# The second projection: where VectorE and ScalarE place the three-part split of a batch

## The chip, the cores and the metric

The kernel runs on one core of one Trainium2 chip. The metric is the device time of one execution in microseconds (us). The median of the runs is compared. A profile is one further execution with the hardware profiler on; its span is the time from the first to the last recorded instruction.

## The reference, cut to what matters

A small transformer of four layers works on x of 8 batches x 256 rows x 256 columns:

```python
x = x + attn_a(layernorm(x))      # causal, rotary, 16 heads of 16
x = x + ffn(layernorm(x))         # 64 experts, 4 of them per row, and a shared part
x = x + attn_b(layernorm(x))      # plain softmax attention, 16 heads of 16
x = x + ffn(layernorm(x))
```

The change lies in the start of `attn_b`, the "second projection". There, for each batch, the rows of x are completed (the expert outputs of the feed-forward layer before are added), normalised, turned, and multiplied with the weights for q, k and v:

```python
mixed = x @ Wqkv.T                # q, k, v of 16 heads
attn = softmax(einsum('gqd,gkd->gqk', q, k) * norm)
ctx = einsum('gqk,gkd->gqd', attn, v)
```

## The kernel before

The work of one core is cut into 8 batches of 256 rows (two tiles of 128). Five engines run programs of their own and meet at semaphores. The loop `r` runs twice: r = 0 is `attn_a` and its feed-forward layer, r = 1 is `attn_b` and its own. All that follows is r = 1.

q and k are kept as three bfloat16 parts each, so that a product of the parts has float32 precision: the first part is the rounded value, the remainder `res` is the value minus the first part, the second part is the rounded remainder, and the last part is the remainder minus the second part. One instruction of each kind handles q and k of a whole batch (128 x 1024). ScalarE makes the first (`first_part`) and the second part (`second_part`), VectorE the remainder (`split_rest`, L1167) and the last part (`split_last`, L1172). The three parts lie in `pt[b % 2]`: two buffers, one for even and one for odd batches. The raw q and k lie in `qr[b % 2]`; there is one `res`.

For each batch b, in the order in which the data flow:

- GpSimd (POOL) gathers eight tiles of expert outputs (L538) into a ring of 16 buffers.
- VectorE adds them into x (`combine`, L1134, eight instructions), takes mean and variance (`batch_norm`), and after ScalarE's square root (L930) the scale and shift (`batch_scale`; its last instruction is L1159).
- ScalarE scales the rows (`normal_rows`, L934), TensorE turns them, ScalarE copies the turned x out of PSUM (`keep_x`, a copy of 128x512 at L874), and TensorE multiplies for q and k (L586) and for v (L606).
- ScalarE copies q and k (`keep_qk`, L946, two instructions) and v (`keep_v`, L874) out of PSUM, and makes the first part (128x1024, L874).
- The split goes on between VectorE and ScalarE, and then the three parts are stored to DRAM (`store_parts`, L356, eight DMAs issued by the sync engine, SP) and come back in another layout, as the operands of the scores (`load_stack`, L364, twelve DMAs per batch).

What sets the order around the change is written out by hand in each engine's program. ScalarE's order of batch b is: second part of b - 1, normal rows of b + 1, q and k of b, turned x of b + 1, first part of b, v of b. VectorE's turn b is: two combines of b, last part of b - 2, six combines of b, norm and scale of b, remainder of b - 1. `first_part` also waits until the store of the batch that used the same buffer has landed:

```python
act.wait_ge(*parts_stored[k](r, (n - (k if not isinstance(n, int) else n % 2)) * 64))
```

A store is 8 DMAs, each of which adds 16, so 64 per batch and two batches per buffer: batch n waits for all stores of its buffer up to batch n - 2. The sync queue takes its DMAs in this order, and a store waits for the last part of its batch:

```python
store_parts(0)
store_parts(1)
sp.wait_ge(cast_done.sem, 1)
for b in range(2):
    sp.wait_ge(*parts_stored[b](r, 128))
    load_stack(b)
for b in range(2, B):
    store_parts(b)
```

The loads of the other stacks come after all stores. `maximum(0, h)` (L1189) is the row maximum of head h of batch 0, the first work of the attention stage; VectorE does four of them between the last splits. POOL waits for the last part of all 8 batches (`p3_ready(r, B)`) before it fills the v tiles (L448, L449, L457), and it spreads the maxima (L462) after that; the attention's second products wait for these.

Of the kernel before, what the change touches and what calls it, by code (L numbers as in the profile page):

```python
# [27 lines left out]
B, S, D = 8, 256, 256  # L28
NT = B * S // P
TB = S // P  # L30
# [5 lines left out]
E, FF, K = 64, 64, 4  # L36
# [27 lines left out]
def pipeline(eng, items, depth, unroll, step):  # L64

    first = 2 * depth
    loops = (items - first) // unroll
    flags = lambda s: [0 <= s - d < items for d in range(depth + 1)]
    for s in range(first):
        step(s, s % unroll, flags(s))  # L70
    with eng.Fori(0, loops) as i:
        for j in range(unroll):
            step(i * unroll + (first + j), (first + j) % unroll, [True] * (depth + 1))
    for s in range(first + loops * unroll, items + depth):
        step(s, s % unroll, flags(s))
# [8 lines left out]
def build(nc, t):  # L84
    with ExitStack() as ctx:
# [240 lines left out]
        def score_bank(n):  # L326

            return ps[(0, 1, 5)[n % 3]]

        def causal(r):  # L330
            return r == 0
# [540 lines left out]
        def _(act):  # L872
            def copy(dst, src):
                return act.activation(dst, src, ACT.Copy)  # L874
# [6 lines left out]
            for r in range(2):  # L881
# [30 lines left out]
                def first_part(n, k, src):  # L912

                    act.wait_ge(*parts_stored[k](r, (n - (k if not isinstance(n, int) else n % 2)) * 64))
                    copy(pt[k][:, 0, :], src).then_inc(p1_ready.sem, 1)

                def second_part(n, k):

                    act.wait_ge(*res_ready(r, n + 1))
                    copy(pt[k][:, 1, :], res).then_inc(p2_ready.sem, 1)  # L920

                def mark_heads(i):

                    copy(ks[i][KR:KM, :, :], hot[KR:KM, :].rearrange("p (h o) -> p h o", o=1).broadcast_to([KM - KR, H, S])
                         ).then_inc(hot_ready.sem, 1)
# [11 lines left out]
                def keep_x(b):  # L937
                    act.wait_ge(*xT_done(r, b + 1))
                    act.wait_ge(*v_done(r, b))
                    copy(xt[:, :, :].rearrange("p c n -> p (c n)"), ps[0][:, :]).then_inc(xt_ready.sem, 1)  # L940
# [9 lines left out]
                def keep_v(b):  # L950
                    act.wait_ge(*v_done(r, b + 1))
                    copy(v_all[:, b * TB:b * TB + TB, :, :].rearrange("p t h d -> p (t h d)"), ps[3][:, :]).then_inc(v_out.sem, 1)
                if r == 0:
                    pipeline(act, B, 2, 2, project_step)
                    act.wait_ge(spread_done.sem, B)
                else:
                    mark_heads(0)
                    mark_heads(1)
                    normal_rows(0)
                    keep_x(0)  # L960
                    for b in range(B):
                        if b >= 1:
                            second_part(b - 1, (b - 1) % 2)
                        if b + 1 < B:
                            normal_rows(b + 1)
                        keep_qk(b)
                        if b + 1 < B:
                            keep_x(b + 1)
                        first_part(b, b % 2, qr[b % 2])
                        keep_v(b)  # L970
                    second_part(B - 1, 1)
                    mark_heads(2)

# [115 lines left out]
        def _(dve):  # L1089
# [15 lines left out]
            def settle():  # L1105

                dve.sem_inc(settled.sem, 1)
# [16 lines left out]
            def combine(run, b, i, terms=range(TB * K)):  # L1124

                for m in terms:
                    k, tt = m // TB, m % TB
                    dve.wait_ge(*g_in[i * TB * K + m](run, 16 * (b // 2 + 1) if isinstance(b, int) else (b - i + 2) * 8))
                    if k:
                        dve.wait_ge(*g_used(run, b * TB * K + (m - 1)))  # L1130
                        settle()
                    at = bass.ds(b * TB + tt, 1)
                    xr = X[:, at, :].rearrange("p a d -> p (a d)")
                    dve.scalar_tensor_tensor(out=xr, in0=gring[i * TB * K + m], scalar=comb[:, at, k:k + 1].rearrange("p a o -> p (a o)"),  # L1134
                                             in1=xr, op0=ALU.mult, op1=ALU.add).then_inc(g_used.sem, 1)

            def batch_norm(b):

                dve.wait_ge(*g_used(0, (b + 1) * TB * K))
                settle()  # L1140
                for tt in range(TB):
                    dve.bn_stats(bstats[:, tt, :], X[:, bass.ds(b * TB + tt, 1), :].rearrange("p a d -> p (a d)")).then_inc(bstat_done.sem, 1)
                dve.wait_ge(bstat_done.sem, (b + 1) * TB)
                settle()
                for tt in range(TB):
                    dve.bn_aggr(bmv[:, tt, :], bstats[:, tt, :]).then_inc(baggr_done.sem, 1)
                dve.wait_ge(baggr_done.sem, (b + 1) * TB)
                settle()
                dve.wait_ge(bsd_ready.sem, b)
                dve.tensor_scalar(bve[:, :], bmv[:, :, 1], EPS_LN, None, ALU.add).then_inc(bve_ready.sem, 1)  # L1150

            def batch_scale(b):

                dve.wait_ge(bsd_ready.sem, b + 1)
                dve.wait_ge(*xn_ready(1, b * TB))
                dve.reciprocal(brstd[:, :], bsd[:, :]).then_inc(brstd_ready.sem, 1)
                dve.wait_ge(brstd_ready.sem, 2 * b + 1)
                settle()
                dve.scalar_tensor_tensor(out=bshift[:, :], in0=bmv[:, :, 0], scalar=-1.0, in1=brstd[:, :],  # L1159
                                         op0=ALU.mult, op1=ALU.mult).then_inc(brstd_ready.sem, 1)  # L1160

            def split_rest(b):

                dve.wait_ge(*p1_ready(1, b + 1))
                dve.wait_ge(*p2_ready(1, b))
                dve.wait_ge(*p3_ready(1, b))
                dve.tensor_tensor(res, qr[b % 2], pt[b % 2][:, 0, :], ALU.subtract).then_inc(res_ready.sem, 1)  # L1167

            def split_last(b):

                dve.wait_ge(*p2_ready(1, b + 1))
                dve.tensor_tensor(pt[b % 2][:, 2, :], res, pt[b % 2][:, 1, :], ALU.subtract).then_inc(p3_ready.sem, 1)  # L1172

            for r in range(2):
# [5 lines left out]
                def maximum(b, h):  # L1180
                    bank = score_bank(b * H + h)
                    dve.wait_ge(*s1_done(r, b * H + h + 1))
                    if causal(r):
                        dve.wait_ge(*mx_ready(r, b * H + h - 1))
                        for tt in range(TB):
                            ins = dve.tensor_tensor_reduce(masked[:, h % 2, tt * P:tt * P + tt * P + P], bank[:, tt * P:tt * P + tt * P + P],  # L1186
                                                           hide[:, P - tt * P:2 * P], -1.0, 3.0e38, ALU.add, ALU.min, mx[:, tt, h:h + 1])
                    else:
                        ins = dve.tensor_reduce(mx[:, 0:TB, h], bank[:, :].rearrange("p (t n) -> p t n", t=TB), AX.X, ALU.max, negate=True)  # L1189
                    ins.then_inc(mx_ready.sem, 1)  # L1190
# [51 lines left out]
                if r == 0:  # L1242
                    pipeline(dve, B, 2, 2, project_step)
                else:
                    for b in range(B + 1):
                        if b < B:
                            combine(0, b, b % 2, range(0, 2))
                        if b >= 2:
                            split_last(b - 2)
                        if b < B:  # L1250
                            combine(0, b, b % 2, range(2, TB * K))
                            batch_norm(b)
                            batch_scale(b)
                        if b == B:
                            maximum(0, 0)
                            maximum(0, 1)
                        if b >= 1:
                            split_rest(b - 1)
                    maximum(0, 2)
                    maximum(0, 3)  # L1260
                    split_last(B - 1)
# [368 lines left out]
```

## Time and profile before

| | us |
|---|---|
| median of 3 runs | 1148.37 |
| lowest and highest run | 1146.1 and 1151.73 |
| profiled execution, its own time | 1150.27 |
| its span | 1148.7 |

The page gives TensorE (PE) 905.9 us of busy time, VectorE (DVE) 703.6, POOL 486.6 and ScalarE (ACT) 468.4. These are sums over stages with different limits. The second projection runs from about 532 to 658 us of the span. In the rows below a line of a timeline is: start in us, duration in us, engine, line, operation, output<-input, shapes, how many instructions are merged in it, and in square brackets how long the engine stood idle before it and what ended that. "SPq" is the sync engine issuing DMAs. A DMA's data land after it is issued.

### The profile page before, as it was taken

The page shows a single profiled execution, that of the slowest core. Times are in us where ns is not written, and L with a number is a line of the kernel's source. Part 1 is how long each engine was busy: PE and PEld are TensorE (multiplying, and loading weights), DVE is VectorE, ACT ScalarE, POOL GpSimd, SP SyncE. Part 2 cuts the span into 40 slices and gives each one's busy share as a digit, 9 for nine tenths or more (in the row PEclk, how much of TensorE's full clock was granted, in tenths as well). Part 3 has the DMA queues.
Part 4 walks back from the last instruction along what each step waited for, and adds up shares of the span by engine and source line. Part 5 has one row for each costly group of instructions (what it writes and reads, how often), then busy time and mean ns, then how long its engine had stood idle before and what let it go on. Part 6 is the DMA issues. An engine that isn't in the chain of part 4 may idle for free. (4 is left out here: it accounts for less than half of the span.)

```text
span 1148.7 us, 23646 instructions
## 1 busy us (share of the span) xinstructions
PE 905.9 (79%) x7450; PEld 685.6 (60%) x7450; DVE 703.6 (61%) x2253; ACT 468.4 (41%) x976; POOL 486.6 (42%) x555
## 2 busy tenths in 40 slices
PE   3996799997999897994675799997999898998000
PEld 2774477655888676883454455546778777786000
DVE  4667888844978543543564699954787743454333
ACT  1644466651211244655343578871211154554000
POOL 3100323216577532333774143323577732331775
PEclk9997699996989998998777799998889998999555
DMA  7194699919994599973487478704722598974443
GB/s 245 31 179 73 131 249 226 297 68 231 237 243 158 175 282 256 278 235 105 127 185 192 82 111 121 102 2 111 182 97 106 163 266 256 283 251 157 119 132 114
DMA packets 159017, 197.06 MB, mean 172 GB/s; under 512 B 17328, under 2 KB 137648, under 8 KB 155824
## 3 DMA queue, kind: packets, MB, share of 16 engines
q1 hardware_dynamic: 104000, 97.70, 39.0%
q0 software_dynamic: 22848, 68.18, 18.7%
q10 hardware_dynamic: 32048, 29.70, 8.4%
q8 instruction: 60, 0.98, 0.4%
q14 instruction: 61, 0.50, 0.1%
HBM read 132.86 MB, written 90.18 MB: 194 GB/s over the span
## 5 line engine op out<-in xcount | busy, mean ns | idle before, releaser
L874 ACT ACTIVATE tmp<-ps 128x256 f32<-128x256 f32 (+1 forms) x344 | 155.3, 478 | 106.3 <-PE ps L827 35.5
L997 ACT ACTIVATE tmp<-ps 128x384 f32<-128x384 f32 (+1 forms) x256 | 134.7, 544 | 56.3 <-PE ps L640 33.6
L499 POOL DMA_INDIRECT xd<-big,slot x128 | 129.2, 1009 | 63.7 <-issue 37.8
L538 POOL DMA_INDIRECT big<-yd,slot x128 | 125.5, 980 | 42.7 <-issue 26.5
L462 POOL COPY arena<-negmax 24x2048 bf16<-24x2048 bf16 x32 | 60.5, 1891 | 148.8 <-ACT negmax L874 120.9
L559 PE MATMUL ps<-arena 96*128 96x256 bf16 (+1 forms) x512 | 98.5, 280 | 10.9 <-DVE tmp L1186 4.7
L1134 DVE SCALAR_TENSOR_TENSOR X<-big,comb,X 128x256 f32<-128x256 f32 x128 | 59.1, 483 | 72.4 <-DMA big<-yd,slot 72.3
L637 PE MATMUL ps<-arena 120*128 120x256 bf16 (+1 forms) x512 | 101.1, 265 | 0.6 <-ACT tmp L997 0.2
L1530 DVE SCALAR_TENSOR_TENSOR tmp<-tmp,ps 128x128 f32<-128x128 f32 x128 | 36.8, 288 | 100.6 <-ACT tmp L1065 100.3
L1540 DVE COPY tmp<-ps 128x256 f32<-128x256 f32 x128 | 54.0, 425 | 55.3 <-PE ps L856 41.8
L1189 DVE TENSOR_REDUCE tmp<-ps 128x2 f32<-128x512 f32 x128 | 81.7, 684 | 8.0 <-PE ps L559 8.0
L586 PE MATMUL ps<-xt,weights 128*128 128x256 f32 x256 | 79.0, 476 | 9.4 <-ACT xt L874 9.0
L1186 DVE CUSTOM_DVE_ANT_0 masked<-ps,hide 128x128 bf16<-128x128 f32 (+1 forms) x256 | 75.9, 352 | 13.4 <-PE ps L559 13.3
L827 PE MATMUL ps<-ident,big 128*128 128x128 f32 x512 | 70.9, 281 | 14.4 <-ACT tmp L874 10.8
L1036 ACT ACTIVATE tmp<-ps 128x512 f32<-128x512 f32 x32 | 19.1, 597 | 153.6 <-PE ps L784 153.6
L515 POOL DMA_DIRECT2D yd<-tmp x64 | 25.7, 402 | 127.7 <-DVE tmp L1540 66.2
L586 PEld LDWEIGHTS ps<-xt,weights 128*128 128x128 f32 x256 | 61.2, 245 | 27.6 <-ACT xt L874 16.2
L559 PEld LDWEIGHTS ps<-arena 96*128 96x128 bf16 x512 | 38.6, 101 | 61.7 <-issue 25.9
L652 PE MATMUL ps<-tmp 128*32 128x256 f32 (+1 forms) x1024 | 74.6, 364 | 0.1
L827 PEld LDWEIGHTS ps<-ident,big 128*128 128x128 f32 x512 | 55.3, 142 | 27.2 <-issue 22.0
L784 PE MATMUL ps<-big,swg 128*128 128x256 f32 x256 | 68.2, 414 | 2.1 <-DVE tmp L1474 2.1
L844 PE MATMUL ps<-tmp,spill 128*64 128x128 f32 x1024 | 68.5, 277 | 0.0
(184 smaller groups left out, 1847.7 us busy)
## 6 DMA issues: line engine op xcount, KB each, us to landing
big<-xd POOLq DMA_DIRECT2D x128, 256.0 KB, 4.8
arena<-parts SPq DMA_DIRECT2D x192, 128.0 KB, 5.9
xd<-zero SPq DMA_DIRECT2D x8, 2048.0 KB, 12.6
spill<-in_we SPq DMA_DIRECT2D x128, 128.0 KB
yd<-tmp POOLq DMA_DIRECT2D x64, 256.0 KB, 3.2
yd<-tmp ACTq DMA_DIRECT2D x64, 256.0 KB, 3.3
arena<-in_we SPq DMA_DIRECT2D x8, 1024.0 KB, 8.7
yd<-zero SPq DMA_DIRECT2D x8, 1024.0 KB, 23.1
```

Of the source, the lines that this page charges most:

```text
L499: pool.indirect_dma_start(xd[:, :], bass.IndirectOffsetOnAxis(ap=slot[:, i, k:k + 1], axis=0), xn_all[:, i, :], None).then_inc(scattered.s ...
L538: pool.indirect_dma_start(gring[n % GRING], None, yd[:, :], bass.IndirectOffsetOnAxis(ap=slot[:, b * TB + m % TB, m // TB:m // TB + 1], ax ...
L559: mm = pe.matmul(bank[:, at:at + keys], qs[i][0:KR, h, tt * P:(tt + 1) * P], ks[i][0:KR, h, 0:keys], start=True, stop=True)
L586: mm = pe.matmul(ps[1 + side][:, j * S:(j + 1) * S], wqk[r][:, c, col:col + P], xt[:, c, :], start=(c == 0), stop=(c == KC - 1))
L637: mm = pe.matmul(bank[:, kb * S:kb * S + S - q0], ks[i][0:KM, h, kb * P:(kb + 1) * P], qs[i][0:KM, h, q0:S], start=True, stop=not causal(r))
L652: mm = pe.matmul(ps[4][32 * j:32 * j + VW, g % 2 * S + q0:g % 2 * S + S], vb[b % 3][:, kb, h, :], prob[h % 8][:, kb * S:kb * S + S - q0], ...
L827: mm = pe.transpose(ps[s % 2][:, c * 2 * P + tt * P:c * 2 * P + tt * P + P], xpair[s % XRING][:, tt, c * P:(c + 1) * P], ident[:, :])
L844: mm = pe.matmul(ps[2 + j % 2][FF * tt:FF * tt + FF, part * P:(part + 1) * P], w[:, tt, c * 2 * FF + part * FF:c * 2 * FF + part * FF + FF ...
L874: return act.activation(dst, src, ACT.Copy)
L997: act.activation(prob[h % 8][:, 0:n], ps[2 + h % 2][:, 0:n], ACT.Exp).then_inc(exp_ready.sem, 1)
L1186: ins = dve.tensor_tensor_reduce(masked[:, h % 2, tt * P:tt * P + tt * P + P], bank[:, tt * P:tt * P + tt * P + P], hide[:, P - tt * P:2 * ...
L1189: ins = dve.tensor_reduce(mx[:, 0:TB, h], bank[:, :].rearrange("p (t n) -> p t n", t=TB), AX.X, ALU.max, negate=True)
```

## The change

VectorE's part of the loop takes the remainder of batch b - 2 (not b - 1) at the end of turn b, and the last part of batch b - 3 (not b - 2) after the first two combines of turn b. What is then left over after the eighth turn is written out behind the loop. ScalarE takes the second part of batch b - 2 (not b - 1) at the start of its order of batch b, and copies v ahead of the first part, not behind it. No instruction is added or taken away, and the programs of SP, POOL and TensorE stay as they are.

```diff
@@ -959,15 +959,16 @@
                     normal_rows(0)
                     keep_x(0)
                     for b in range(B):
-                        if b >= 1:
-                            second_part(b - 1, (b - 1) % 2)
+                        if b >= 2:
+                            second_part(b - 2, b % 2)
                         if b + 1 < B:
                             normal_rows(b + 1)
                         keep_qk(b)
                         if b + 1 < B:
                             keep_x(b + 1)
+                        keep_v(b)
                         first_part(b, b % 2, qr[b % 2])
-                        keep_v(b)
+                    second_part(B - 2, 0)
                     second_part(B - 1, 1)
                     mark_heads(2)
 
@@ -1242,20 +1243,21 @@
                 if r == 0:
                     pipeline(dve, B, 2, 2, project_step)
                 else:
-                    for b in range(B + 1):
-                        if b < B:
-                            combine(0, b, b % 2, range(0, 2))
+                    for b in range(B):
+                        combine(0, b, b % 2, range(0, 2))
+                        if b >= 3:
+                            split_last(b - 3)
+                        combine(0, b, b % 2, range(2, TB * K))
+                        batch_norm(b)
+                        batch_scale(b)
                         if b >= 2:
-                            split_last(b - 2)
-                        if b < B:
-                            combine(0, b, b % 2, range(2, TB * K))
-                            batch_norm(b)
-                            batch_scale(b)
-                        if b == B:
-                            maximum(0, 0)
-                            maximum(0, 1)
-                        if b >= 1:
-                            split_rest(b - 1)
+                            split_rest(b - 2)
+                    split_last(B - 3)
+                    split_rest(B - 2)
+                    maximum(0, 0)
+                    maximum(0, 1)
+                    split_last(B - 2)
+                    split_rest(B - 1)
                     maximum(0, 2)
                     maximum(0, 3)
                     split_last(B - 1)
```

## Rows read from the trace of the kernel before

**Rows 1.** The page, its first line.
```profile
span 1148.7 us, 23646 instructions
```

**Rows 2.** The chain that ended last, stage's end: start, us, what.
```profile
649.26 1.13 DVE tmp L1167
...
651.60 1.15 DVE tmp L1172
```

**Rows 3.** Timeline of one turn, ScalarE and VectorE.
```profile
570.86 0.16 DVE L1159 SCALAR_TENSOR_TENSOR bshift<-bmv,brstd 128x2 f32<-128x2 f32 x1 [0.15 <-DVE brstd L1156]
...
571.06 1.09 ACT L934 ACTIVATE xn<-X,bshift,brstd 128x256 f32<-128x256 f32 x2 [0.55 <-DVE bshift L1159]
...
572.05 1.06 ACT L946 ACTIVATE tmp<-ps 128x512 f32<-128x512 f32 x2
...
573.40 0.60 ACT L874 ACTIVATE xt<-ps 128x512 f32<-128x512 f32 x1 [0.29 <-ACT tmp L946]
573.89 1.05 ACT L874 ACTIVATE tmp<-tmp 128x1024 bf16<-128x1024 f32 x1
...
574.84 0.59 ACT L874 ACTIVATE big<-ps 128x512 f32<-128x512 f32 x1
574.98 1.23 DVE L1167 TENSOR_TENSOR tmp<-tmp 128x1024 f32<-128x1024 f32 x1 [3.96 <-ACT tmp L874]
...
576.23 1.06 ACT L874 ACTIVATE tmp<-tmp 128x1024 bf16<-128x1024 f32 x1 [0.80 <-DVE tmp L1167]
...
577.32 1.25 DVE L1172 TENSOR_TENSOR tmp<-tmp 128x1024 bf16<-128x1024 f32 x1 [0.33 <-ACT tmp L874]
...
583.21 0.16 DVE L1159 SCALAR_TENSOR_TENSOR bshift<-bmv,brstd 128x2 f32<-128x2 f32 x1 [0.15 <-DVE brstd L1156]
```

**Rows 4.** Timeline of VectorE, ends of the scaling of batches 0 and 1.
```profile
548.61 0.16 DVE L1159 SCALAR_TENSOR_TENSOR bshift<-bmv,brstd 128x2 f32<-128x2 f32 x1 [0.15 <-DVE brstd L1156]
...
558.76 0.16 DVE L1159 SCALAR_TENSOR_TENSOR bshift<-bmv,brstd 128x2 f32<-128x2 f32 x1 [0.15 <-DVE brstd L1156]
```

**Rows 5.** Timeline of the sync queue, which issues stores and loads.
```profile
578.61 5.43 SPq L356 DMA_DIRECT2D parts<-tmp  x8
584.14 11.48 SPq L364 DMA_DIRECT2D arena<-parts  x24
595.66 12.97 SPq L356 DMA_DIRECT2D parts<-arena  x8
...
652.77 5.12 SPq L356 DMA_DIRECT2D parts<-tmp  x8
660.23 59.89 SPq L364 DMA_DIRECT2D arena<-parts  x57
```

**Rows 6.** Timeline of ScalarE, first part of batch 4.
```profile
616.30 1.06 ACT L874 ACTIVATE arena<-tmp 128x1024 bf16<-128x1024 f32 x1 [2.11 <-DMA parts<-arena]
```

**Rows 7.** Windows: stretch, length, engines' busy us, clock, DMA share, GB/s.
```profile
612.00:616.00 4.00, 2.87 (x8) 2.21 (x9) 0.00 (x0) 1.90 (x4) 3.07 (x4) 0.50 1.11 367
661.00:671.50 10.50, 10.50 (x89) 5.90 (x88) 9.57 (x24) 8.25 (x16) 3.11 (x3) 0.84 1.04 149
```

**Rows 8.** One line's instructions, the gathers: ns min/median/max, first and last start.
```profile
L538 POOL DMA_INDIRECT big<-yd,slot x64: 942/946/1781, 534.2 to 617.0; - x64
...
DMA to landing us min/median/max: 2.7/3.5/12.5
```

**Rows 9.** Timeline of VectorE, turns 6 and 7.
```profile
619.74 1.23 DVE L1172 TENSOR_TENSOR arena<-tmp,arena 128x1024 bf16<-128x1024 f32 x1 [0.33 <-ACT arena L874]
...
625.54 0.16 DVE L1159 SCALAR_TENSOR_TENSOR bshift<-bmv,brstd 128x2 f32<-128x2 f32 x1 [0.15 <-DVE brstd L1156]
...
637.81 0.16 DVE L1159 SCALAR_TENSOR_TENSOR bshift<-bmv,brstd 128x2 f32<-128x2 f32 x1 [0.15 <-DVE brstd L1156]
```

**Rows 10.** Timeline of the stage's end, VectorE and POOL.
```profile
650.31 1.28 DVE L1189 TENSOR_REDUCE tmp<-ps 128x2 f32<-128x512 f32 x2
...
651.52 1.22 DVE L1172 TENSOR_TENSOR tmp<-tmp 128x1024 bf16<-128x1024 f32 x1
...
652.87 0.15 POOL L448 MEMSET tmp<- 128x32 f32 x1 [34.91 <-DVE tmp L1172]
```

**Rows 11.** Window of attention: engines in order PE, PEld, DVE, ACT, POOL.
```profile
675.00:690.00 15.00, 15.00 (x154) 8.21 (x151) 13.79 (x37) 12.29 (x24) 5.69 (x5) 1.00 0.77 123
```

## The prediction

> **What bounds the kernel now.** I read four views, in this order. The page gives the span [rows 1]. The chain of work that ended last shows whether this stage lies on the path: near the stage's end the chain runs through VectorE's remainder and last part of the last batch [rows 2], so what moves the last part moves the rest. The timeline of one turn then shows what a turn waits for [rows 3]. From the end of one scaling (571.02: the 570.86 row plus 0.16) to that of the next (583.37) it takes 12.35 us. VectorE stands idle for 3.96 us of it, until ScalarE has made the first part; then remainder, second part and last part follow one another between two engines, ending at 578.57, and the six combines, the statistics and the next scaling take 4.80 more. Where no part is split yet, a turn is 10.15 us (548.61 to 558.76) [rows 4]: that is the pace of the gathers, eight per batch.
>
> The fourth view is the sync queue's timeline, and it decides my forecast [rows 5]. The queue takes its work in the written order: stores of batches 0 and 1, the 24 loads of stacks 0 and 1, then the stores of batches 2 to 7. The first loads go out at 584.14, right behind the store of batch 1. The store of batch 2 is issued from 595.66, though its last part, a turn after batch 1's (578.57), was done about five microseconds earlier, and its eight DMAs take 12.97 us to issue instead of 5.12 (the store of batch 7). ScalarE's first part of batch 4, which reuses batch 2's buffer, starts at 616.30 after 2.11 us of waiting on that store [rows 6]. So from the first load to the landing of store 2 it is 32.1 us, and before the change this costs only 2.1 us, since the first part was not wanted sooner.
>
> **The change, part by part.** No operation is added or removed; the same eight remainders (1.23 us), last parts (1.25), second parts (1.06) and v copies (0.59) are placed elsewhere [rows 3].
>
> *The turn.* VectorE no longer waits for the first part: the remainder it takes is of the batch before, whose first part is long done. But its last part now waits for a second part which ScalarE, in its own order, makes only after scaled rows, q/k copies, the turned x, the v copy and a first part. From the rows of the turn: from the end of the scaling to the end of the first part 3.92 us (574.94); 0.5 for the v copy moved ahead of it (starts are 0.95 apart for a big activation, 0.49 for the turned x); about 0.96 for the second part right behind; 0.04 and 1.25 for the last part. Sum 6.66, where it was 7.55 before. With the same 4.80 behind it, a steady turn becomes 11.46 us: a gain of 0.9 per turn, not of the whole 3.96. The v copy ahead costs its 0.5 here; its v matmuls are done by then, so nothing new waits for it. The remainder and two combines are hidden in VectorE's wait for the second part.
>
> *The start.* Turn 2 has no split ahead of its scaling any more and goes at the gathers' pace: scaling ends at 558.92 + 10.15 = 569.1 (was 571.02). Turns 3 and 4 follow at 11.46: 580.5 and 592.0 (batch 4's was at 595.5).
>
> *The last parts come a turn later.* This is the price. Batch 1's last part ends in turn 4, at 580.5 + 6.66 = 587.2, where it ended at 578.57: 8.6 us later although the turns are shorter. The store of batch 1 goes with it, and so do the 24 loads behind it, from about 592.7. Then comes the store of batch 2, for which ScalarE's first part of batch 4 will wait: it would be wanted at about 592.0 + 11.5 + 3.4 = 607. Call the time at which it may start X. If the queue behaves as before, X = 592.7 + 32.1 = 624.8. The lower bound: loads without any gathers beside them, as of stack 2 from 660.23 on, take some 11.4 us for 12 (the window that ends at 671.5 moves 149 GB/s with the DMA engines full) [rows 7], so 24 take about 21.8 and end at 614.5; the store's data then take some 4 us (the 4 us from 612 on, which carried it before, moved 367 GB/s in all): X = 618.5. Gathers are issued until 617.0 [rows 8], and those seen next to the loads land late (12.5 us at worst). They run at POOL's pace and not at the splits', so they compete with the loads here for as long as before. I take X = 624, near the upper end.
>
> The Trainium skill (DMA: Bandwidth & Descriptors, Bandwidth) gives loads of 1 MB 341 GB/s; by that rate 24 loads of 128 KB would be an estimated 9.2 us, and the hold would be gone. The trace differs: loads that had the engines to themselves moved 149 GB/s.
>
> *After the hold.* VectorE's last part of batch 3 waits for ScalarE's second part, that is queued behind the held first part, and behind that last part on VectorE stand six combines and the scaling of turn 6, for which TensorE's next batch waits. Before, the last part that followed the held first part (619.74) led to a scaling end at 625.70, 5.96 later [rows 9]. Now the last part starts two activations after X, so the scaling of batch 6 ends at X + 2.1 + 5.96 = X + 8.0, and that of batch 7, a turn later, at X + 19.5. Before, from 616.30 to batch 7's scaling (637.97) it was 21.7: 2.2 gained.
>
> *The tail.* With s the end of batch 7's scaling: first part of batch 6 at s + 3.4, second part of 5 until s + 5.4, last part of 5 until s + 6.7. Its store lands 7.46 us later, as the store of batch 7 did (652.77, next loads at 660.23) [rows 5]: s + 14.1. Only then may the first part of batch 7 start, which uses the same buffer; then second part of 6 (until s + 16.2), last part of 6 (s + 17.5), remainder of 7 (s + 18.6), second part of 7 and two maxima of 0.64 beside it (s + 19.8), last part of 7 until s + 21.0. Before it was 637.97 to 652.74 [rows 9, 10], 14.8 us. So the tail costs 6.3 more: before, batch 7's first part found batch 5's store landed.
>
> *Sum.* X + 19.5 + 21.0 = X + 40.5 against 652.74: with X = 624 the last split ends at 664.5, 11.8 us later; with 618.5 it is 6.3, with 624.8 it is 12.6. POOL waits for exactly this (34.91 us before, on VectorE's last part) before it copies v and spreads the maxima [rows 10], and attention behind it is bound by TensorE without a gap (15.00 of 15.00 us at a granted clock of 1.00, the 2.4 GHz level) [rows 11], so no slack gives it back. The profiled execution took 1150.27 us for a span of 1148.7, so it would become 1162.1. It is 1.9 above the median of the runs, 1148.37; the median becomes **1160 us**.
>
> **The rivals.**
> *No hold: faster.* If store 2 landed by 607, turns 5 to 7 would run at 11.46, batch 7's scaling would end at 626.4 and, with the long tail, the last part at 647.4 against 652.74: 5.3 us gained, 1143. It decides at X = 612.2, where time is unchanged. VectorE's 3.96 us of idleness in every turn speaks for it; loads at 149 GB/s even when alone, and the order of the sync queue, speak against. Chance 0.06. The skill's rate, above, is the one that would give this case.
>
> *A short hold: no change.* X between 612.2 and 618, so at most 5.7 us lost: 1148 to 1154. It would take loads faster than alone in the trace, or a tail in which the store of batch 5 lands early enough to hide some of the 6.3. Chance 0.16.
>
> *A longer hold.* Gathers of turn 5 landing late beside the shifted loads, or the stores of batches 0 and 1 landing later than first parts 2 and 3 are wanted (both are within about half a microsecond of being late: last part end to first part wanted is 4.80 + 3.4 = 8.2, a store takes 7.46 alone), move X and everything behind it by 1 to 4 us more: 1161 to 1165, worse than my sum. Chance 0.10.
>
> **How the numbers follow.** The likeliest case, a hold of X between 618 and 625, has 0.68; its own range is 1154 to 1162. A change of 0.5%, 5.7 us, is about what runs of this kernel can tell from none. Slower by more than that holds my case and the longer hold: 0.77 after rounding off for its lower edge; within it 0.17; faster 0.06. The range from 1151 to 1164 takes in half of the short hold and most of the longer one and leaves out somewhat less than 2 in 10.
>
> **What would show it.** In the profile after: the scaling of batch 4 ends near 592 and the turns before it are shorter than 12; VectorE's idle time ahead of the remainder is gone and stands ahead of the last part; the 24 loads are issued from about 593; ScalarE's first part of batch 4 waits 14 to 18 us for a store, and VectorE and TensorE stand still meanwhile; the first part of batch 7 waits some 3 us for a store; POOL's wait for the last part ends near 664. It is wrong if the loads start by 585, if no first part waits for a store, or if attention ends no later although POOL starts later.

## The result, and the profile after

| | median, us | runs |
|---|---|---|
| before | 1152.22 | 10 (the first three of them were known: 1148.37) |
| changed | 1164.52 | 10 |
| ratio | 1.0105, 95% interval 1.0075 to 1.0135 | |

The change makes the kernel slower by 12.3 us (by the interval, 8.6 to 15.6); the sum had said 11.8. The time itself, 1164.52, lies 0.5 us above the range (1151 to 1164). Medians and ratios here and below are of fast runs: a run more than 1.5% above the fastest of its kernel on its chip counts as slow and is left out.

The two profiled executions reach this stage at different times. In the changed kernel the first gather goes out at 530.12 us, in the kernel before at 534.2 [rows 8], four microseconds that no part of the change can have made: the change begins behind that gather, and in three later profiles of the kernel before it goes out at 531.2, 535.3 and 533.1. So the stage is measured from its first gather. The row is from POOL's timeline of the changed kernel:

```profile
530.12 1.04 POOL L538 DMA_INDIRECT big<-yd,slot  x1 [2.15 <-DMA yd<-tmp]
```

The sync queue's timeline of the changed kernel answers to [rows 5]:

```profile
583.91 5.28 SPq L356 DMA_DIRECT2D parts<-tmp  x8
589.29 11.42 SPq L364 DMA_DIRECT2D arena<-parts  x24
600.76 14.13 SPq L356 DMA_DIRECT2D parts<-arena  x8
624.12 5.12 SPq L356 DMA_DIRECT2D parts<-tmp  x8
```

The loads start at 589.29, 59.2 us after the first gather; before it was 50.0. Right behind them the eight DMAs of store 2 take 14.13 us to issue. ScalarE's timeline of the changed kernel shows all first parts that wait for a store; before, there was the one of [rows 6]:

```profile
580.63 1.06 ACT L874 ACTIVATE arena<-tmp 128x1024 bf16<-128x1024 f32 x1 [1.25 <-DMA parts<-arena]
...
592.91 1.06 ACT L874 ACTIVATE tmp<-tmp 128x1024 bf16<-128x1024 f32 x1 [0.79 <-DMA parts<-tmp]
...
620.83 1.06 ACT L874 ACTIVATE arena<-tmp 128x1024 bf16<-128x1024 f32 x1 [15.61 <-DMA parts<-arena]
...
653.95 1.06 ACT L874 ACTIVATE tmp<-tmp 128x1024 bf16<-128x1024 f32 x1 [3.17 <-DMA parts<-tmp]
```

These are the first parts of batches 2, 3, 4 and 7. The third is the hold, 15.61 us; the fourth is the longer tail. What queues up behind the hold is seen in VectorE's timeline (L1160 ends a scaling, L1173 is a last part; the line numbers are one higher than before) and in POOL's; they answer to [rows 9, 10]:

```profile
588.49 0.16 DVE L1160 SCALAR_TENSOR_TENSOR bshift<-bmv,brstd 128x2 f32<-128x2 f32 x1 [0.15 <-DVE brstd L1157]
...
622.87 1.22 DVE L1173 TENSOR_TENSOR tmp<-tmp 128x1024 bf16<-128x1024 f32 x1 [18.25 <-ACT tmp L874]
...
628.66 0.16 DVE L1160 SCALAR_TENSOR_TENSOR bshift<-bmv,brstd 128x2 f32<-128x2 f32 x1 [0.15 <-DVE brstd L1157]
...
640.01 0.16 DVE L1160 SCALAR_TENSOR_TENSOR bshift<-bmv,brstd 128x2 f32<-128x2 f32 x1 [0.15 <-DVE brstd L1157]
...
659.69 1.23 DVE L1173 TENSOR_TENSOR tmp<-tmp 128x1024 bf16<-128x1024 f32 x1
```
```profile
661.04 0.15 POOL L448 MEMSET tmp<- 128x32 f32 x1 [48.51 <-DVE tmp L1173]
```

VectorE waits 18.25 us ahead of one last part, because the second part that it needs is queued on ScalarE behind the held first part. TensorE runs dry too, as the windows of the changed kernel show (columns as in [rows 7]): no matmul at all in the six microseconds around the hold's end, at a granted clock of 0.50, the 1.2 GHz level.

```profile
605.00:618.00 13.00, 7.33 (x24) 5.79 (x24) 0.00 (x0) 0.22 (x1) 5.70 (x7) 0.76 1.02 239
618.00:624.00 6.00, 0.00 (x0) 0.00 (x0) 1.13 (x1) 2.00 (x2) 0.00 (x0) 0.50 0.34 102
```

The steps of the sum, each as time after the first gather (the forecast's times less 534.2):

| | before | forecast | after |
|---|---|---|---|
| scaling of batch 2 ends | 36.9 | 34.9 | 34.9 |
| scaling of batch 4 ends | 61.3 | 57.8 | 58.5 |
| first load of stack 0 | 50.0 | 58.5 | 59.2 |
| first part of batch 4 starts (X) | 82.1 | 89.8 | 90.7 |
| scaling of batch 7 ends | 103.8 | 109.3 | 110.0 |
| last split ends | 118.6 | 130.3 | 130.8 |

The delay is not given back behind the stage: from the last split to the end of the span it is 496.0 us before and 496.7 after.

### The profile page after: what moved, and what is told of

Same layout as the page of the kernel before. It is cut to its first block and busy times, and to the rows that moved or that the text cites. A ratio compares the mean times of both kernels' runs of the same rounds, so it can differ in the third digit from the quotient of the medians.

```text
span 1157.6 us, 23646 instructions
## 1 busy us (share of the span) xinstructions
PE 900.0 (78%) x7450; PEld 681.1 (59%) x7450; DVE 703.9 (61%) x2253; ACT 467.5 (40%) x976; POOL 485.2 (42%) x555
## 5 line engine op out<-in xcount | busy, mean ns | idle before, releaser
L1135 DVE SCALAR_TENSOR_TENSOR X<-big,comb,X 128x256 f32<-128x256 f32 x128 | 59.2, 482 | 75.0 <-DMA big<-yd,slot 74.8
L1532 DVE SCALAR_TENSOR_TENSOR tmp<-tmp,ps 128x128 f32<-128x128 f32 x128 | 36.9, 288 | 98.4 <-ACT tmp L1066 98.0
L1187 DVE CUSTOM_DVE_ANT_0 masked<-ps,hide 128x128 bf16<-128x128 f32 (+1 forms) x256 | 76.0, 353 | 13.7 <-PE ps L559 13.5
L586 PE MATMUL ps<-xt,weights 128*128 128x256 f32 x256 | 76.1, 463 | 9.6 <-ACT xt L874 9.2
L586 PEld LDWEIGHTS ps<-xt,weights 128*128 128x128 f32 x256 | 59.2, 237 | 26.7 <-ACT xt L874 16.2
```

The lines of the kernel that those rows point to most:

```text
L586: mm = pe.matmul(ps[1 + side][:, j * S:(j + 1) * S], wqk[r][:, c, col:col + P], xt[:, c, :], start=(c == 0), stop=(c == KC - 1))
```

## The experiments

Each ratio is against runs of the kernel before on the same chip. "Stage end" is the end of the last split after the first gather, in the profile of that kernel.

**Loads of stacks 0 and 1 moved out of the way, in the changed kernel.**

```diff
-                for b in range(2):
-                    sp.wait_ge(*parts_stored[b](r, 128))
-                    load_stack(b)
-                for b in range(2, B):
-                    store_parts(b)
...
+                    store_parts(2)
+                    store_parts(3)
+                    sp.wait_ge(*parts_stored[0](r, 128))
+                    load_stack(0, (0,))
+                    store_parts(4)
+                    load_stack(0, (1,))
+                    store_parts(5)
+                    sp.wait_ge(*parts_stored[1](r, 128))
+                    load_stack(1)
+                    store_parts(6)
+                    store_parts(7)
```

`(0,)` stands for the six loads of the q side of a stack, `(1,)` for the six of its k side.

> The changed kernel with one more edit, in the sync queue of the second projection: the 24 loads of stacks 0 and 1 no longer stand between the stores of batches 1 and 2, but six behind store 3, six behind store 4 and twelve behind store 5. Theory (the loss is the hold of batch 4's first part behind these loads, and the longer tail): ScalarE's wait of 15.6 us ahead of the first part of batch 4 falls below 2 us, turns run at 11.5 us, the last split ends 2 to 5 us earlier after the first gather than in the kernel before (118.6 us); time 1 to 6 us below the kernel before. Rival (the new order is slower in itself, by a second part that VectorE waits for in every turn): time stays 8 to 12 us above the kernel before.

Measured: 1146.14 against 1150.77, ratio 0.9952 (0.9921 to 0.9984); stage end 115.5. ScalarE's timeline has only these waits for stores left around batches 4 and 5:

```profile
607.15 1.06 ACT L887 ACTIVATE arena<-tmp 128x1024 bf16<-128x1024 f32 x1 [0.15 <-DMA parts<-arena]
...
618.85 1.06 ACT L887 ACTIVATE tmp<-tmp 128x1024 bf16<-128x1024 f32 x1 [0.48 <-DMA parts<-tmp]
```

One edit of the DMA order, with the engines' orders untouched, turns 12 us of loss into 5 us of gain. The turn itself is not what is slow; turns 5 and 6 take 11.4 us each. The longer tail is still there: the first part of batch 7 waits 2.87 us for a store.

**The same edit on the kernel before.**

> The kernel before with the same edit of the sync queue alone. Theory: it gains what the loads cost before, 2.1 us of waiting for store 2 and some 3.5 us of late gathers in turn 5: 3 to 6 us below the kernel before, so the change's order has no advantage left over the old one beyond its shorter turns. Rival (the loads cost the old order nothing but the 2.1 us seen as a wait): 0 to 2 us below.

Measured: 1143.68 against 1150.77, ratio 0.9942 (0.9914 to 0.997); stage end 113.5. So the loads cost the old order as well: 5.1 us of stage and 7.1 of time, somewhat more than expected and more than the 2.1 us that stood there as a wait. Its turns 5 and 6, 15.7 and 14.5 us long, went down to 12.1 and 12.2. With the loads out of the way in both, the old order ends its stage 2.0 us before the changed one: with the longer tail, the shorter turns gain nothing.

**The tail alone, in the changed kernel.** The remainder of batch 5 is taken in turn 7 right behind the last part of batch 4, and ScalarE makes its second part ahead of the rows of batch 7; batches 5 and 6 are finished early. Only VectorE's side of the edit is shown.

```diff
+                        if b == B - 1:
+                            split_rest(B - 3)
                         combine(0, b, b % 2, range(2, TB * K))
...
-                        if b >= 2:
+                        if 2 <= b < B - 1:
                             split_rest(b - 2)
                     split_last(B - 3)
                     split_rest(B - 2)
+                    split_last(B - 2)
                     maximum(0, 0)
                     maximum(0, 1)
-                    split_last(B - 2)
```

> The changed kernel with the tail alone altered: remainder of batch 5 is taken in turn 7 right behind the last part of batch 4, and the last parts of batches 5 and 6 follow early, so that the store of batch 5 is out before batch 7's first part is wanted. The sync queue is as in the kernel before. Theory: batch 4's first part is held for 15 us as before, from batch 7's scaling to the last split it takes 13 to 15 us, not 21; time 3 to 7 us above the kernel before, about 6 below the changed kernel. Rival (the tail is hidden or sets nothing): same time as the changed kernel, 10 to 12 us above.

Measured: 1156.61 against 1150.77, ratio 1.0058 (1.0028 to 1.0089); stage end 125.2. The hold is still there (15.24 us); from the scaling of batch 7 to the last split it is 644.84 to 659.81, 15.0 us:

```profile
644.68 0.16 DVE L1163 SCALAR_TENSOR_TENSOR bshift<-bmv,brstd 128x2 f32<-128x2 f32 x1 [0.15 <-DVE brstd L1160]
...
658.59 1.22 DVE L1176 TENSOR_TENSOR tmp<-tmp 128x1024 bf16<-128x1024 f32 x1
```

In the changed kernel the same stretch is 20.7 us (640.17 to 660.92). Hold and tail are two losses, and each can be taken away by itself.

**A third buffer for the parts, in the changed kernel.** Stores, second and last parts use the three buffers in the same way; that is left out here.

```diff
+        pt1 = pt + [spill[:, 0:1536].bitcast(BF16).rearrange("p (s n) -> p s n", s=3)]
...
-                    act.wait_ge(*parts_stored[k](r, (n - n % 2) * 64))
-                    copy(pt[k][:, 0, :], src)
+                    act.wait_ge(*stored1(n % 3, 128 * (n // 3)))
+                    copy(pt1[n % 3][:, 0, :], src)
```

> The changed kernel with a third buffer for the three parts, so that a first part waits for the store three batches back and not two. Sync queue and the engines' orders are as in the changed kernel. Theory: no hold at batch 4; store 2, still behind the 24 loads, now holds batch 5's first part, for about 5 us; the first part of batch 7 waits for no store and the tail is some 17 us; time 2 to 6 us below the kernel before. Rival (the stall is not the buffer's but the DMA engines' load, late gathers above all): still 5 us or more above the kernel before.

Measured: 1149.02 against 1150.77, ratio 0.9994 (0.9963 to 1.0024); stage end 119.2. No first part waits for a store any more, and yet only the loss is gone; the expected gain did not come. VectorE's timeline shows where it went: combines wait for gathers while the loads are under way, and turns 5 and 6 take 15.1 and 17.0 us.

```profile
600.03 0.48 DVE L1162 SCALAR_TENSOR_TENSOR X<-big,comb,X 128x256 f32<-128x256 f32 x1 [2.58 <-DMA big<-yd,slot]
...
615.14 0.48 DVE L1162 SCALAR_TENSOR_TENSOR X<-big,comb,X 128x256 f32<-128x256 f32 x1 [2.31 <-DMA big<-yd,slot]
617.05 0.49 DVE L1162 SCALAR_TENSOR_TENSOR X<-big,comb,X 128x256 f32<-128x256 f32 x1 [1.43 <-DMA big<-yd,slot]
```

Neither expectation was met: the waits for a buffer (the hold, and the 3.17 us of the tail) made the 12 us of loss, as the theory says, but with them gone the late gathers were the next bound, as the rival says.

**One part of the change: the v copy.** Alone on the kernel before (`keep_v(b)` ahead of `first_part(b)`):

> One part of the change alone, on the kernel before: the v copy ahead of the first part. Theory: each turn grows by the 0.5 us by which the first part starts later, partly taken back where the first part of batch 4 waits for store 2 anyway: 0 to 3 us above the kernel before. Rival (the v copy ahead is what makes the change slow): 6 us or more above.

Measured: 1151.92 against 1151.87, ratio 0.9976 (0.994 to 1.0011): no difference that can be told. Its one profile shows turns 2 to 4 of 12.6 us (12.1 to 12.4 before), a wait of 5.24 us for store 2 and a stage end of 124.9; the runs do not show this as time. And the changed kernel with the v copy behind the first part again:

> The changed kernel with that one part undone: the v copy behind the first part again. Theory: turns could shorten by 0.5 us, but the first parts of batches 2 and 3 already wait for stores, so the loads and the hold stay where they are: within 2 us of the changed kernel, 9 to 13 us above the kernel before. Rival: 6 us or less above.

Measured: 1164.81 against 1151.87, ratio 1.0108 (1.0075 to 1.0141), 12.9 us above; hold 14.81 us, stage end 130.1. So the runs give the v copy's place no part in the loss that can be told.

**Both repairs together.**

> Both repairs together on the changed kernel: the loads of stacks 0 and 1 spread behind stores 3 to 5, and the tail caught up in turn 7. Theory (hold and tail are two separate losses, and the shorter turns are a real gain): no hold, the scaling of batch 7 ends some 94 to 96 us after the first gather, the last split 13 to 15 us later, at 108 to 111 (118.6 in the kernel before, 113.5 there with the loads spread); time 7 to 12 us below the kernel before. Rival (the old order with the loads spread already has all there is to gain): 5 to 7 us below, as that one measured.

Measured: 1145.67 against 1151.87; the ratio of 0.9958 (0.9913 to 1.0003) leaves it unclear whether it is faster at all. The stage end, 109.2, is as forecast, but TensorE's timeline shows a new wait in attention, at the first scores of batch 2:

```profile
667.52 0.61 PE L572 MATMUL ps<-arena 96*128 96x256 bf16 x2 [4.38 <-DMA arena<-parts]
```

The loads that were pushed back now make stack 2 late. Most of the gain in the stage, 9.4 us, was given back in attention: the last spreading of maxima there started 225.8 us after the first gather, against 227.9 before. Of the 7.2 us between, 4.4 are this wait. Another 2.6 are matmuls that took longer: the 1018 recorded from the last split to that spreading were busy for 109.7 us, in the kernel before for 107.1. TensorE had run at a granted clock of 1.00, the 2.4 GHz level, until the wait (655 to 663 us); right behind it, from 667.5 to 671 us, it was granted 0.50, the 1.2 GHz level, and from 673 on 1.00 again.

**And with six loads of stack 2 sent earlier.** The edit adds `load_stack(2, (1,))` right behind `store_parts(7)`; k of stack 2 overlaps no buffer of the parts.

> The kernel with both repairs and one thing more: the six k loads of stack 2, which need no buffer of the parts, go out right behind store 7 and not after it has landed. With both repairs alone the last split ended 9.4 us earlier after the first gather than in the kernel before, but TensorE then waited 4.4 us for stack 2 and the time fell by 0.4% only. Theory (what is gained in the stage is lost again where stack 2 lands late): that wait falls below 1.5 us, and the time lies 6 to 11 us below the kernel before. Rival (the DMA engines are full all the way, so the other six loads land as late as before): the wait stays at 3 us or more, and the time 4 to 5 us below.

Measured: 1141.16 against 1155.36, ratio 0.9878 (0.9853 to 0.9903). This is the lowest ratio of all, and TensorE no longer waits for a stack there. Its stage end (111.6) is 7.0 us earlier than in the profile before and its last spreading of maxima (221.4) 6.4. The measured 14.2 is more than either expectation and twice what the profile shows. Part of it may be the profile: the profiled run, 1145.93, was the slowest of its six. The old order was not run with these six loads sent earlier, so how much of the 14.2 needs the new order is not shown.

**The changed kernel again, on that chip.**

> The changed kernel once more, beside runs of the kernel before on the same chip. Theory (the change costs 12 us in the second projection, and what else moves is the level of a chip's runs): 10 to 14 us above the kernel before. Rival (part of the first ratio was chance): 6 us or less, or 16 and more.

Measured: 1162.34 against 1155.36, ratio 1.006 (1.0034 to 1.0086), 7.0 us above: between the two expectations. Its stage is as in the first profile (hold 15.72 us, stage end 130.2). Its last spreading of maxima is at 240.4, 19.0 us after that of the fastest version; their medians differ by 21.2, their profiled runs by 16.8. Against the profile of the kernel before, which was taken ahead of the prediction, the two versions lie 6.4 earlier and 12.5 later; against its runs beside them, 14.2 lower and 7.0 higher. That points to runs of the kernel before that are 5 to 8 us longer here than its profile would make them; as it was not profiled beside them, this is not shown.

**Three more profiles of the kernel before.**

> The kernel before, unchanged, profiled again. The ratios of one and the same change differed between chips (1.0105 and 1.006) while its stage took the same 130 to 131 us after the first gather in both profiles. Theory (the kernel before varies in this stage: its own wait for store 2 was 2.1 us in the one profile that was shown, and 5.2 us in a variant with the v copy ahead): in this look or the next two the last split ends 3 us or more later than 118.6 us after the first gather. Rival (the level moves ahead of the stage or behind it): 118.6 within 1.5 us in all three looks, and the first gather or the rest moves.

> The same as the look before it, a second time: theory, the end of the last split varies by 3 us or more between looks; rival, it stays at 118.6 within 1.5 us.

> The same, a third time: theory, the end of the last split varies by 3 us or more between looks; rival, it stays at 118.6 within 1.5 us.

Measured stage ends: 118.2, 114.3 and 121.4, beside 118.6 in the profile shown before the prediction. The spread of 7 us speaks against the rival; it goes both ways from 118.6, where the theory had looked for one 3 us later or more (the latest is 2.8 later). Most of it, 6 us, is there when the first part of batch 4 starts, one row from ScalarE's timeline of each profile:

```profile
612.87 1.06 ACT L874 ACTIVATE arena<-tmp 128x1024 bf16<-128x1024 f32 x1 [2.37 <-DMA parts<-arena]
```
```profile
613.30 1.06 ACT L874 ACTIVATE arena<-tmp 128x1024 bf16<-128x1024 f32 x1 [0.47 <-DMA parts<-arena]
```
```profile
617.02 1.06 ACT L874 ACTIVATE arena<-tmp 128x1024 bf16<-128x1024 f32 x1 [2.80 <-DMA parts<-arena]
```

From the first load (at 581.22, 585.45 and 582.97) to this row it is 31.7, 27.9 and 34.1 us; the loads start 50.0, 50.1 and 49.9 us after the first gather. So store 2 lands sooner or later behind the same loads from one execution to the next, and the kernel before follows it. The three runs took 1149.42, 1147.59 and 1154.58 us, in the order of their stage ends; one more run of it on that chip took 1160.64.

## Why the prediction was right or wrong, point by point

- *The start* (turn 2 at the gathers' pace, scaling of batch 2 at 34.9) was right. *The turn* of 11.46 us was right where no store or gather stood in the way: turn 3 took 11.1 us and turn 7 11.4. Turn 4 took 12.5 and turn 5 13.1, against the sign that the turns before the hold are shorter than 12: the stores of batches 0 and 1 held first parts by 1.25 and 0.79 us, the rival of *a longer hold* in small, and one combine of turn 5 waited 0.76 us for a gather. Turn 4 is why the loads start 0.7 us later than forecast, most of the 0.9 us by which X came later; turn 5 cost X nothing, since X waits for store 2.
- *The last parts come a turn later*, and the loads with them: shown. From the first load to X it was 31.5 us (forecast 31.3, from 592.7 to 624), and the loads moved out of the way remove the hold. That this came out to 0.2 us is luck in part. In three more profiles with the loads in this place (the second of the changed kernel, the tail alone, the v copy behind) it was 30.5, 29.9 and 29.0, and the reason given, gathers that compete with the loads for as long as before, did not hold: they went on for 22.3 us beside the loads (589.29 to 611.58), where it was 32.9 before (584.14 to 617.0).
- That the loads cost the kernel before only the 2.1 us of the wait was wrong: without them in the way it gained 5.1 us of stage. The sum does not rest on this.
- *After the hold* and *the tail*: 19.3 us from X to the scaling of batch 7 (19.5) and 20.7 from there to the last split (21.0); the tail undone alone is worth 5.6 us of stage (6.3).
- *No hold* did not happen. The Trainium skill (DMA: Bandwidth & Descriptors, Bandwidth) gives its 341 GB/s for loads of 1 MB; in the same table a load of 64 KB has 138 GB/s. The loads here are of 128 KB, and the 149 GB/s of the trace [rows 7] lie near the second figure. The landing took about as long as it did before.
- *The sum* of 11.8 us measured 12.3, closer than the interval (8.6 to 15.6) or the scatter of the kernel before (7 us of stage from profile to profile) can vouch for. **The step that failed is the last one, the base:** "It is 1.9 above the median of the runs, 1148.37; the median becomes **1160 us**." The three known runs were low: ten have a median of 1152.22, and sets of 33, 18 and 17 runs on three chips 1150.77, 1151.87 and 1155.36. Of the 4.4 us by which 1160.2 fell short, 3.9 are this base and 0.5 the sum; with 1152.22 the sum gives 1164.0. The range failed with it: its upper end, 1164, was made of holds alone, and left no room for a base known from three runs that differ by 5.6 us.
- What stays open: why the loss of 12.3 us was 7.0 in the second measurement. The kernel before was not profiled beside it. That its stage varies by 7 us from profile to profile is shown; that this made the difference there is not. Open too is what holds store 2: its place behind the loads in one queue, or the load of the DMA engines as such. Moving the loads takes away both, and no run here moves only one.

## What to carry to other kernels

A wait that is taken off one engine by delaying a step also delays what that step releases: follow it to the DMA queue, and see what stands in the queue between its store and the next. Here 24 loads in front of a store delayed its landing, and taking away the buffer's wait only moved the cost to the gathers, the next transfers on the same engines. Forecast a difference, and put it on a base with the base's own scatter in the range.

## What the runs showed of the hardware

- Issuing a DMA on the sync queue is not always cheap: the eight DMAs of a store took 5.1 us to issue with the queue free, 14.13 us behind 24 loads in the changed kernel and 16.24 in the third of the later profiles of the kernel before. The Trainium skill (DMA: Bandwidth & Descriptors, Queues, rings and completion order) says that descriptors of one ring are consumed in order, while each engine takes turns between the queues. The trace of the changed kernel fits this: store 2 landed 20.1 us after its first DMA was issued behind the loads (600.76 to 620.83), and gathers from POOL's queue, issued beside them, after at most 13.7 us. With the queue free a store landed after 7.4 us (646.56 to 653.95).
- A wait of TensorE cost more than its own length: behind 4.4 us without its operands (both repairs together) the matmuls at a granted clock of 0.50 took 2.6 us more.
- The landing of one and the same store behind the same 24 loads varied from 27.9 to 34.1 us, from the first load, over four profiles of one kernel.
